# Nodes without edges run together with the scalar scores of layer 2; position look-ups and the residual add change place in layer 0

### What is the reference?

```python
edge_index = jnp.stack([src, dst])
x = _layernorm(x + _L0_gnn_ref(x, W1, b1, W2, b2, edge_index, 16))    # relu([x_i, x_j - x_i] @ W1 + b1) @ W2 + b2, mean over incoming edges
x = _layernorm(x + _L1_gnn_ref(x, ..., edge_attr_3, edge_index))      # attention, 8 heads of 32
x = _layernorm(x + _L2_gnn_ref(x, Wv, bv, wq, bq, wk, bk, src, dst))  # attention, scores q[src] + k[dst]
x = _layernorm(x + _L3_gnn_ref(x, edge_index, ...))                   # graph convolution with self loops, then linear
```

### Which lines change?

Three moves. (1) `untouched_nodes` (main part) is called where `scalar_scores` was, and `scalar_scores` runs inside it: in step j every engine does its part of untouched step j and then its part of scalar tile j, at the same lags as before. (2) The 196 look-ups move to GpSimd's stream in `edge_mlp`: the map scatters go out two a tile over the first 98 tiles, and from tile 100 on two look-ups a tile. (3) In `edge_mlp` the add of b2 to the destination rows moves from GpSimd to VectorE. The tail call of 80 nodes stays behind `edge_mlp`, without its look-up.

```diff
+LOOK = 100
+def run_beside(step, lag, unroll, units, other):
+    for j in range(max(units + lag, TILES + other.lag if other else 0)):
+        if j < units + lag:
+            step(j // unroll, j % unroll)
+        if other and j < TILES + other.lag:
+            other.step(j // UNROLL, j % UNROLL)
...
         edge_mlp(nc, d, m)
-        untouched_nodes(nc, d, m, out, P, 0, 2, PLAIN_COLS // 2, 3 * BATCH, BATCH, GROUP)
         untouched_nodes(nc, d, m, out, TAIL, P * PLAIN_COLS, 1, 1, 1, 1, 1)
         gat_scores(nc, d, m)
         gat_softmax(nc, m)
         gat_sum(nc, d, m)
-        scalar_scores(nc, d, m)
+        untouched_nodes(nc, d, m, out, P, 0, 2, PLAIN_COLS // 2, 3 * BATCH, BATCH, GROUP, scalar_scores)
         scalar_softmax(nc, m)
...
 (edge_mlp, gpsimd)
+                def look_up(i):
+                    if i == 0:
+                        hold(pool, s.map_out, 16 * TILES)
+                    pool.indirect_dma_start(m.idx_l1[:, i, 0:1], None, m.node_map,
+                                            bass.IndirectOffsetOnAxis(ap=m.idx_l0[:, i, 0:1], axis=0)).then_inc(s.found, 16)
...
-                        pool.indirect_dma_start(m.node_map,
-                                                bass.IndirectOffsetOnAxis(ap=col(m.map_idx, k.t), axis=0),
-                                                col(m.edge_id, k.t), None,
-                                                bounds_check=NODES - 1, oob_is_err=False)\
-                            .then_inc(s.map_out[k.slot], 16)
-                    if k := at(g, u, 1):
-                        hold(pool, s.dst_in[k.slot], 16 * (k.turn + 1))
-                        hold(pool, s.y_done, k.t - (2 * RING - 1))
-                        pool.tensor_tensor(res[:, k.half, k.slot, :], xd[:, k.slot, :], m.b2[:], ALU.add).then_inc(s.res_done, 1)
+                        for i in range(2 * k.t, min(2 * k.t + 2, TILES)):
+                            pool.indirect_dma_start(m.node_map, bass.IndirectOffsetOnAxis(ap=col(m.map_idx, i), axis=0),
+                                                    col(m.edge_id, i), None, bounds_check=NODES - 1, oob_is_err=False)\
+                                .then_inc(s.map_out, 16)
+                        for i in range(2 * (k.t - LOOK), 2 * (k.t - LOOK) + 2):
+                            if 0 <= i < TILES:
+                                look_up(i)
...
-                run_steps(pool, step, 1, LONG)
+                run_steps(pool, step, 0, LONG)
+                for i in range(2 * (TILES - LOOK), TILES):
+                    look_up(i)
...
 (edge_mlp, vector, between x_low and group_shift)
+                    if k := at(g, u, 1):
+                        dve.wait_ge(s.dst_in[k.slot], 16 * (k.turn + 1))
+                        wait(dve, s.y_done, k.t - (2 * RING - 1))
+                        dve.tensor_tensor(res[:, k.half, k.slot, :], xd[:, k.slot, :], m.b2[:], ALU.add).then_inc(s.res_done, 1)
...
 (untouched_nodes)
-                steps(sp, step, ROWS_LAG)
+                steps(sp, step, ROWS_LAG, beside.sync and beside.sync(sp))
+                beside.end(sp)
...
-                    if main and inside:
-                        look_up(g * unroll + u)
-                steps(pool, step, 5)
+                steps(pool, step, 5, beside.pool and beside.pool(pool))
...
-                steps(act, step, ROWS_LAG)
+                steps(act, step, ROWS_LAG, beside.act and beside.act(act))
...
-                steps(dve, step, NORM + 1)
+                steps(dve, step, NORM + 1, beside.dve and beside.dve(dve))
...
 (scalar_scores: the same instructions, waits and lags, returned as steps for run_beside)
+    def sync(sp):
+        def step(g, u):
+            if k := tile_at(g, u, 0):
+                load_sources(sp, m, s, xs, s.scaled, k)
+            if k := tile_at(g, u, 8):
+                hold(sp, s.x2_done, k.t + 1)
+                sp.dma_start(tile_rows(m.x2_src, k.t), x2[:, k.slot, :]).then_inc(s.x2_out[k.slot], 16)
+        return Side(step, 8)
```

More of the change, by code:

```diff
@@ L90, in run_steps @@
         step(tiles // unroll + u // unroll, u % unroll)
+Side = namedtuple("Side", "step lag")
+Beside = namedtuple("Beside", "sync pool act dve end")
+def run_beside(step, lag, unroll, units, other):
[4 more added lines that the diff above has]
+            other.step(j // UNROLL, j % UNROLL)
 def wait(eng, sem, value):
@@ L736, in edge_mlp @@
              "edge_in", "edge_dst_in", "edge_gap_done", "edge_sum", "edge_chain", "edge_ask", "edge_root",
-             "edge_rows_done", "edge_put"] + GROUP_SEMS
-    rings = ["src_in", "dst_in", "src_out", "state_out", "map_out"]
+             "edge_rows_done", "edge_put", "map_out", "found"] + GROUP_SEMS
+    rings = ["src_in", "dst_in", "src_out", "state_out"]
     ctx, s = phase(nc, "edge_mlp", names, rings, [("key_in", 2), ("edge_out", 2)])
@@ L789, in _ @@
                         .then_inc(s.edge_dst_in, 16)
-                run_steps(pool, step, 1, LONG)
-                for slot in range(RING):
-                    pool.wait_ge(s.map_out[slot], 16 * (TILES // RING))
+                run_steps(pool, step, 0, LONG)
+                for i in range(2 * (TILES - LOOK), TILES):
+                    look_up(i)
                 for slot in range(RING):
@@ L800, in _ @@
                 pool.wait_ge(s.edge_put, 32)
+                pool.wait_ge(s.found, 16 * TILES)
             @block.sync
@@ L1044, in __call__, with untouched_nodes @@
         self.eng.nop(nofuse=True)
-def untouched_nodes(nc, d, m, out, n, first, width, units, unroll, batch, group):
+def untouched_nodes(nc, d, m, out, n, first, width, units, unroll, batch, group, start=None):
     main = units > 1
@@ L1054, in untouched_nodes @@
     names = ["seen", "tr_done", "evac_done", "var_done", "sigma_done", "square_done", "root_t_done",
-             "parts_done", "turned", "parts_in", "proj_done", "found", "pool_chain", "zeroed", "dve_chain",
+             "parts_done", "turned", "parts_in", "proj_done", "pool_chain", "zeroed", "dve_chain",
              "y_done", "bn_done", "norm_var_done", "root_done", "recip_done", "shift_done", "rows_done"]
@@ L1059, in untouched_nodes @@
     with ctx:
+        beside = start(nc, m, ctx) if start else Beside(None, None, None, None, lambda sp: None)
         tag = "main_" if main else "tail_"
@@ L1081, in at, with steps @@
             return tile_at(g, u, lag, unroll, units)
-        def steps(eng, step, lag):
-            run_steps(eng, step, lag, unroll, units, 2)
+        def steps(eng, step, lag, other):
+            run_beside(step, lag, unroll, units, other)
         def batch_end(g, u, lag):
@@ L1136, in _ @@
             def _(pool):
-                def look_up(t):
-                    pool.indirect_dma_start(m.idx_l1[:, t, 0:1], None, m.node_map,
-                                            bass.IndirectOffsetOnAxis(ap=m.idx_l0[:, t, 0:1], axis=0)).then_inc(s.found, 16)
                 pool.memset(split[:], 0.0).then_inc(s.zeroed, 1)
@@ L1186, in step @@
                 def step(g, u):
-                    inside = not (isinstance(g, int) and g >= units // unroll)
                     if batch_end(g, u, 1):
@@ L1280, in step @@
                         ins.then_inc(s.turned, 1)
-                steps(pe, step, B)
+                steps(pe, step, B, None)
             @block.vector
@@ L1789, in overlay @@
     gather_pos(pool, m, s, k, xs[:, k.slot, :], table, m.idx_l1[:, k.t, 0:1], s.src_in[k.slot])
[L1792 to L1843, removed]
@@ new lines, in scalar_scores, with sb, end, pool @@
+def scalar_scores(nc, m, ctx):
+    own, s = phase(nc, "scalar_scores", ["scaled", "x2_done", "q_done"], ["x_in", "src_in", "x2_out"])
+    ctx.enter_context(own)
+    def sb(name, shape, dt=F32):
+        return ctx.enter_context(nc.sbuf_tensor("ss_" + name, shape, dt))
+    xs = sb("xs", [P, RING, FEAT])
+    ax, x2, junk = sb("ax", [P, 2, FEAT]), sb("x2", [P, RING, FEAT]), sb("junk", [P, 2, FEAT])
+    alpha, beta, gamma = (m.affine[:, 0, j, :] for j in range(3))
+    def sync(sp):
[6 more added lines that the diff above has]
+        return Side(step, 8)
+    def end(sp):
+        for slot in range(RING):
+            sp.wait_ge(s.x2_out[slot], 16 * (TILES // RING))
+    def pool(eng):
+        def step(g, u):
+            if k := tile_at(g, u, 2):
+                overlay(eng, m, s, xs, m.state[2], k)
+        return Side(step, 2)
+    def act(eng):
+        def step(g, u):
+            if k := tile_at(g, u, 6):
+                eng.wait_ge(s.src_in[k.slot], 16 * (k.turn + 1))
+                wait(eng, s.x2_done, k.t - 1)
+                eng.activation(ax[:, k.pair, :], xs[:, k.slot, :], ACT.Identity, bias=col(gamma, k.t),
+                               scale=col(alpha, k.t)).then_inc(s.scaled, 1)
+        return Side(step, 6)
+    def dve(eng):
+        def step(g, u):
+            if k := tile_at(g, u, 7):
+                wait(eng, s.x2_out[k.slot], 16 * k.turn)
```

(9 more changed lines are left out.)

### What does the profiler show before the change?

One profiled execution on the slowest core, in us unless ns is written; L12 is line 12 of the kernel. 1 busy time (PEld: TensorE's weight loads), 2 busy tenths in 40 slices (PEclk: granted clock), 3 DMA queues, 4 the chain that ended last, 5 costly groups with the idle time before them and its releaser, 6 DMA issues. The chain is left out here.

```text
span 4112.1 us, 85427 instructions
## 1 busy us (share of the span) xinstructions
PE 3232.5 (79%) x20257; PEld 2744.8 (67%) x20257; DVE 3231.3 (79%) x12476; ACT 2083.2 (51%) x4904; POOL 2425.1 (59%) x2972
## 2 busy tenths in 40 slices
PE   2999999999588888599999739992006777677786
PEld 1999999999577777477777527771004666566675
DVE  4677787788677777477777789996668999888887
ACT  0344444444377777566555416664443666554444
POOL 1878888888366566366666213335771333477776
PEclk7999999999799999799999869996558999899999
DMA  1576665554334544355555228886775888767775
GB/s 57 101 121 122 124 123 123 123 123 123 122 142 180 180 180 180 118 149 147 147 146 147 75 78 251 253 254 194 224 218 176 266 267 262 240 209 224 223 234 175
DMA packets 567390, 699.01 MB, mean 170 GB/s; under 512 B 95498, under 2 KB 509478, under 8 KB 556908
## 3 DMA queue, kind: packets, MB, share of 16 engines
q1 hardware_dynamic: 431852, 519.22, 41.3%
q0 software_dynamic: 78592, 122.93, 14.4%
q10 hardware_dynamic: 56448, 51.41, 3.7%
HBM read 493.09 MB, written 257.72 MB: 183 GB/s over the span
## 5 line engine op out<-in xcount | busy, mean ns | idle before, releaser
L838 PE MATMUL bank<-mlp_x_high,w 128*128 128x256 f32 x1568 | 439.3, 280 | 0.0
L839 PE MATMUL bank<-mlp_x_low,w 128*128 128x256 f32 x1568 | 438.9, 280 | 0.0
L840 PE MATMUL bank<-mlp_x_high,w 128*128 128x256 f32 x1568 | 438.6, 280 | 0.0
L1270 PE MATMUL bank<-w_res,main_xT 128*128 128x256 f32 x1560 | 405.8, 391 | 0.0
L899 ACT CAST mlp_x_high<-bank 128x512 fp32r<-128x512 f32 x196 | 114.9, 586 | 573.0 <-PE bank L851 570.2
L1886 POOL TENSOR_TENSOR sc_res<-sc_rows,bl_all 128x256 f32<-128x256 f32 x196 | 151.0, 770 | 333.2 <-ACT sc_rows L659 333.2
L1707 POOL TENSOR_TENSOR gc_msg<-gc_h,score 128x256 f32<-128x256 f32 x196 | 121.4, 619 | 366.2 <-PE bank L1748 225.7
L2024 PE MATMUL bank<-w_gcn,gn_aggT 128*128 128x256 f32 x784 | 226.9, 414 | 112.1 <-DVE gn_y L2061 111.6
L1270 PEld LDWEIGHTS bank<-w_res,main_xT 128*128 128x128 f32 x1560 | 274.6, 196 | 48.1 <-issue 3.2
L838 PEld LDWEIGHTS bank<-mlp_x_high,w 128*128 128x128 f32 x1568 | 295.3, 188 | 0.0
L840 PEld LDWEIGHTS bank<-mlp_x_high,w 128*128 128x128 f32 x1568 | 294.7, 188 | 0.0
(11 more groups left out here) (455 smaller groups left out, 11884.8 us busy)
## 6 DMA issues: line engine op xcount, KB each, us to landing
main_xin<-x SPq DMA_DIRECT2D x39, 1280.0 KB
out<-main_y SPq DMA_DIRECT2D x39, 1280.0 KB
x_src<-mlp_xs SPq DMA_DIRECT2D x196, 128.0 KB
state<-mlp_rows SPq DMA_DIRECT2D x196, 128.0 KB
gs_xs<-x_src SPq DMA_DIRECT2D x196, 128.0 KB
h_src<-gs_h SPq DMA_DIRECT2D x196, 128.0 KB
gc_h<-h_src SPq DMA_DIRECT2D x196, 128.0 KB
gc_own<-state SPq DMA_DIRECT2D x196, 128.0 KB, 3.2
```

The lines of the kernel that those rows point to most:

```text
L838: pe.matmul(out_ap, high, x_high[:, q, c, :], start=c == 0, stop=False)
L839: pe.matmul(out_ap, high, x_low[:, q, c, :], start=False, stop=False)
L840: ins = pe.matmul(out_ap, low, x_high[:, q, c, :], start=False, stop=c == 2 * FC - 1)
L1270: pe.matmul(to, xT[:, k.body_slot, w, c, :], m.w_res[:, c, :], start=c == 0, stop=False)
```

### What were the times without the change?

| | before |
|---|---|
| median of three runs | 4108.95 us (4107.95 to 4110.39) |
| profiled execution | 4114.06 us, span 4112.1 us |
| `edge_mlp`, `mlp_res` first to last | 100.4 to 1048.4 us, 196 tiles |
| `untouched_nodes`, first load to last store issued | 1103.3 to 1695.0 us, 195 steps |
| `scalar_scores`, first load to last store issued | 2807.2 to 3080.3 us, 196 tiles |
| PE / DVE / ACT / POOL busy over the span | 79% / 79% / 51% / 59% |

### What happened to the run time?

New time over old: 0.998, so close to no change.

The changed kernel takes 4101.36 us (median of ten, 4094.18 to 4105.98) against 4109.65 us before (median of ten, 4105.15 to 4112.82): ratio 0.998, 95% interval 0.997 to 0.9989, 8.3 us faster. The forecast was 4090 us, a gain of 19 us.

What follows compares the result with a forecast made beforehand. GpSimd was taken to bound the edge perceptron, and a loop through the load the untouched stage. +50 + 207 - 284 = -27 us; with a little side traffic, 4090 us, range 4010 to 4170; faster 0.5, same 0.12, slower 0.38.

Steps and rivals of the forecast that it cites:

- Layer 0, forecast +50 us: Edge perceptron: GpSimd sets the pace; swapping its add for a fourth indirect DMA takes a tile from 4.9 to about 5.17 us.
- The stage's own time goes, forecast -284 us: Scalar scores: their separate stage, 2807 to 3083 us with its barrier, disappears, about -284 us.
- the merged groups cost more, forecast +207 us: Merged stage: 39 groups of five steps at 19.3 us take 753 us against 546 before, so +207 us.
- 12.8 us from the landing of a load to the issue of the next: Merged stage: SyncE's holds let the next group's load go out only after VectorE's fourth step, at 12.8 us.
- 6.5 us until that one lands: Merged stage: the load, no longer right behind the 1.28 MB store, lands in about 6.5 us instead of 8.6.
- the slower outcome that the forecast named: Merged stage: load sharing DMA engines still takes 8.6 us, group 21.4 us, +82 us, about 4164 us; slower overall 0.38.
- SyncE's holds tie the load to the current step: Merged stage: SyncE also waits each step for scalar results, delaying the next load; reason given for doubting a hidden load.
- The forecast's other side: Merged stage: load hidden, VectorE's 16 us a group sets the pace, about 3954 us; held less likely, no separate chance.
- 8 us allowed for side traffic: Whole kernel: a little lost to side traffic in the load's way, taking the -27 us sum to about 4090 us.
- its other two outcomes: Merged stage: load still taking 8.6 us, about 4164 us, or load hidden, about 3954 us and held less likely.

### Why was the prediction right in direction and main mechanism, and its gain too large?

**The main cause.** The change took only 8 us off because the gain of one part was nearly eaten by the loss of another. Running the scalar scores beside the nodes without edges is worth 42 us: with the same look-ups and the same add but separate stages the kernel took 4143.4 us, merged 4101.4. The look-ups and the add moved together, without the merge, cost 36 us: they took the last tile of the edge perceptron (layer 0) from 1076.1 to 1125.6 us, and gave some 12 us back in the stage that the look-ups left. The add moved alone had taken 7 us off, so the look-ups cost some 43. And the merge gave no more because of one wait: VectorE waits 4.9 us in each group of five steps for the group's own 1.28 MB load. With that load issued three steps earlier, and nothing else changed, the kernel took 3925.2 us, 176 us less.

**Layer 0, forecast +50 us.** Measured +49.5 us. The forecast took GpSimd's stream from 4.9 to 5.17 us a tile, as three indirect DMAs and an add became four indirect DMAs, each about 1.0 us with a gap of 0.30 us ahead; over all tiles it went from 4.87 to 5.16, which is 57 us, and the stage's start and end gave 8 us back. The reason given, that GpSimd set the pace before, was only half the truth: with the add taken from GpSimd and nothing else changed, the stage's tile went from 4.81 to 4.79 us while GpSimd began to wait, up to 4.8 us at a time. Another part had been as slow, by its busy time (800 of 800 us) TensorE. The sum did not suffer, because a stream that becomes longer than the common pace costs the same whichever engine shared it.

**The stage's own time goes, forecast -284 us, and the merged groups cost more, forecast +207 us.** The profile marks give -595.8 us where the untouched stage was and +542.0 us where the merged one is, a net of -53.8 us against the forecast -77. This is the step that failed, and it is the size of one term. A group was put at 19.3 us, made of 12.8 us from the landing of a load to the issue of the next and 6.5 us until that one lands. The 6.5 us had no trace behind it, and it was too short: over the last 33 loads the landing took 7.8 us on average (6.96 to 8.85), nearer to the 8.6 us of the slower outcome that the forecast named. The 12.8 us was met, 12.9 on average, and for its reason: it is four VectorE steps of 3.2 us, and VectorE's five steps take 2.94 us four times and 3.95 once, 3.14 on average. So a group behind the first six intervals took 20.66 us, 1.4 more than forecast. That the whole stage was only 21 us above the forecast, and not some 50, is luck: the first six intervals, most of them before the first output store, took 15.6 us each, which the forecast did not foresee.

What stretches the load is read, not tested. The first load of the stage, ahead of any store, landed after 5.6 us. In the 7.4 us of a later one, the DMA engines moved 279 GB/s x 7.4 us = 2.06 MB, of which 1.31 MB (1280 KB) are the load; the rest is scalar traffic and what was left of the store. No run took this other traffic away.

The Trainium skill, "DMA: Bandwidth & Descriptors", section "Anatomy of one DMA — SWDGE (gpsimd) path", gives a fit for a single transfer of that path, 2.0 us and the bytes over 436 GB/s. By it 1.31 MB would take an estimated 5.0 us; these loads come from SyncE's queue and are not alone, and their measured 5.6 us for the first and 7.0 to 8.9 us later decide.

**SyncE's holds tie the load to the current step.** The forecast said so, and the trace agrees: the load no longer followed the store at once (0.5 us before), but 5.8 us behind it, when the scalar tile's results of the step before were there. That its issue time is what sets the stage is shown, not only read: one step earlier took 69 us off, three steps earlier 176 us, and then VectorE was busy 93% of the time and a group took 15.7 us (15.0 with the first intervals). The forecast's other side, a hidden load with VectorE's 16 us a group and a kernel of about 3954 us, was that state, reached by a program that issues the load in time.

**The clock.** The forecast had no term for it, and the runs show none that is needed. While a load was awaited TensorE stood idle 5.3 us, and the granted clock was 0.50 over the 4.8 us after it; over the stage it was 0.83, and from 2400 to 2900 us it was 0.93 with the load issued three steps earlier. But VectorE's share of a group without the wait is 15.8 us (20.66 - 4.89) at the lower clock and 15.7 us at the higher one. The Trainium skill, "TensorE: Matmul & The Clock Gate", section "What's actually happening", tells of exactly two states, 1.2 GHz after idling and 2.4 GHz when busy; the windows of this trace, 0.50 behind the wait and 1.00 later in the group, agree.

**What remains.** The forecast's terms add up to -27 us, that is 4082 us; with 8 us allowed for side traffic it became 4090. (The 4164 and 3954 us of its other two outcomes were reckoned without those 8.) The trace's span fell by 9.4 us, 18 short of the 27: 23 from the two stages above, 1 from layer 1, which lies between them, and -6, unforecast, from the last two stages, whose cause stays open.

### What carries over to other kernels?

Before two stages are put together, look at the order in which the DMA-issuing engine goes through its program: a hold for one stream's result also holds the other stream's load, and the wait that a stage has alone is carried into the merged one. Issue the large load some steps ahead first (here 176 us), and then judge the merge (here 42 us with the wait in it). No run issued the load earlier in the separate stages. As an estimate, if all 127 us that VectorE waited for it went from the kernel with separate stages and the same look-ups (4143 us), it would take about 4016 us, still some 90 us more than the merged one with early loads. Two engines at the same pace look like one bottleneck in a profile; to unload one gains little (7 us here), and to load it costs in full, so work "moved to where there is room" needs a stream whose gaps, the 0.30 us ahead of every indirect DMA among them, are summed first.

### What did the runs show of the hardware that was not expected?

Taking the add from GpSimd made VectorE faster although it got the add. Groups of VectorE from 400 to 900 us, kernel before:

```profile
L942 DVE TENSOR_TENSOR mlp_h_low<-mlp_h,mlp_h_high 128x512 fp32r<-128x512 f32 x103 | 106.9, 1038 | 3.5
L931 DVE TENSOR_TENSOR mlp_x_low<-bank,mlp_x_high 128x512 fp32r<-128x512 f32 x102 | 70.5, 691 | 90.7 <-ACT mlp_x_high L899 90.7
L940 DVE CAST mlp_h_high<-mlp_h 128x512 fp32r<-128x512 f32 x102 | 58.0, 568 | 4.2
...
L953 DVE TENSOR_SCALAR mlp_same<-mlp_key,dst_col 128x128 fp32r<-128x128 f32 x102 | 46.5, 456 | 0.0
```

The same groups with only the add moved:

```profile
L926 DVE TENSOR_TENSOR mlp_x_low<-bank,mlp_x_high 128x512 fp32r<-128x512 f32 x103 | 71.2, 691 | 139.2 <-ACT mlp_x_high L894 139.2
L942 DVE TENSOR_TENSOR mlp_h_low<-mlp_h,mlp_h_high 128x512 fp32r<-128x512 f32 x102 | 70.6, 693 | 3.5
...
L940 DVE CAST mlp_h_high<-mlp_h 128x512 fp32r<-128x512 f32 x102 | 43.3, 424 | 0.0
...
L932 DVE TENSOR_TENSOR mlp_res<-mlp_xd,b_all 128x256 f32<-128x256 f32 x102 | 42.3, 415 | 0.0
L953 DVE TENSOR_SCALAR mlp_same<-mlp_key,dst_col 128x128 fp32r<-128x128 f32 x102 | 28.2, 277 | 0.0
```

Three groups (`mlp_h_low`, `mlp_h_high`, `mlp_same`) fell from 1038 + 568 + 456 = 2062 ns to 693 + 424 + 277 = 1394 ns a tile, more than the 415 ns of the add on VectorE; on GpSimd the add had taken 1022 ns on average in the same stretch. GpSimd's indirect DMAs are the same in both runs, so its add is what had slowed VectorE. A group of the same kind and size whose first input lies in PSUM, TensorE's output memory (`mlp_x_low`, from `bank`), took 691 ns in both. That the add on GpSimd was slowed in turn is only read from its spread, 0.72 to 1.28 us in the kernel before.

The Trainium skill, "SBUF — State Buffer", section "SBUF: two separate sides", describes one pair of ports that VectorE and GpSimd share under an exclusive lock, so that one blocks the other for a whole instruction; on VectorE's side it names instructions in a two-port mode, or with two inputs in SBUF. The trace agrees for the two of these groups that can be told apart by their inputs: `mlp_h_low`, with both in SBUF, went from 1038 to 693 ns, `mlp_x_low`, with one in PSUM, stayed at 691.
